# ScalarE makes the first tap of six of Q's eight turns of a depthwise convolution, GpSimd the other three taps of each

## What was changed

ScalarE gets six `tap.0` steps (Q's turns 2 to 7) between its copies of the projections. On GpSimd these turns start with the second tap, after `first_tap[Q]`, and count six increments of `pool_taps` and not seven, so every wait on that semaphore now reads its value from a table. Turns 0 and 1 stay as they were.

```diff
     "scalar": """
-        ... kT.3 kU.3 kC.3 proj.Q.2 proj.Q.3
-        proj.Q.4 pack.3.0 xp exp_set eg.0 proj.Q.5 proj.Q.6 proj.Q.7 proj.V.0 proj.V.1 kroot.0 silu_set silu.Q.0
+        ... kT.3 kU.3 kC.3 proj.Q.2 proj.Q.3 tap.0.2 tap.0.3
+        proj.Q.4 pack.3.0 tap.0.4 xp exp_set eg.0 proj.Q.5 tap.0.5 proj.Q.6 proj.Q.7 tap.0.6 tap.0.7
+        proj.V.0 proj.V.1 kroot.0 silu_set silu.Q.0
...
+POOL_DONE = {}
+for b in POOL_TURNS[Q]:
+    POOL_DONE[b] = max(POOL_DONE.values(), default=0) + N_POOL_TAPS - (b in FIRST_TAPS[Q])
...
             if b in POOL_TURNS[s]:
-                engine.wait_ge(pool_taps, N_POOL_TAPS * (POOL_TURNS[s].index(b) + 1))
+                engine.wait_ge(pool_taps, POOL_DONE[b])
...
             def convolve(s, b):
-                at, pair = N_POOL_TAPS * POOL_TURNS[s].index(b), slice(2 * b, 2 * b + 2)
-                turn = STAGED.index((s, b))
-                acc = chan_q[:, pair, :]
-                pool.wait_ge(staged, turn + 1)
-                for back in range(TAPS):
+                pair, acc, turn = slice(2 * b, 2 * b + 2), chan_q[:, 2 * b:2 * b + 2, :], STAGED.index((s, b))
+                before = max((POOL_DONE[i] for i in POOL_TURNS[s][:POOL_TURNS[s].index(b)]), default=0)
+                at = POOL_DONE[b] - 2 * (TAPS - 1)
+
+                def times(back, to):
                     first = TAPS - 1 - back
-                    dst = shifted[:, (back + 1) % 2] if back else acc
-                    if back == 1 and at:
-                        pool.wait_ge(pool_taps, at)
-                    if back == 3:
-                        pool.wait_ge(pool_taps, at + 3)
-                    pool.tensor_tensor(dst, raw_q[:, pair, first:first + P],
+                    pool.tensor_tensor(to, raw_q[:, pair, first:first + P],
                                        w_conv[:, s, pair, first:first + 1].broadcast_to([P, 2, P]),
                                        ALU.mult).then_inc(pool_taps, 1)
-                    if back:
-                        pool.wait_ge(pool_taps, at + 2 * back)
-                        pool.tensor_tensor(acc, acc, dst, ALU.add).then_inc(pool_taps, 1)
+
+                if b in FIRST_TAPS[s]:
+                    pool.wait_ge(first_tap[s], FIRST_TAPS[s].index(b) + 1)
+                else:
+                    pool.wait_ge(staged, turn + 1)
+                    times(0, acc)
+                for back in range(1, TAPS):
+                    made = shifted[:, (back + 1) % 2]
+                    if back == 1 and before:
+                        pool.wait_ge(pool_taps, before)
+                    if back == 3:
+                        pool.wait_ge(pool_taps, at + 2)
+                    times(back, made)
+                    pool.wait_ge(pool_taps, at + 2 * back - 1)
+                    pool.tensor_tensor(acc, acc, made, ALU.add).then_inc(pool_taps, 1)
```

More of the change, by code:

```diff
@@ new lines @@
+    "scalar": """xnT gates proj.K.0 proj.K.1 proj.K.2 at.0 at.1 gcb.0 at.2 proj.K.3 at.3 gcb.1 gcb.2 proj.K.4 gcb.3 silu_set silu.K.0 proj.K.5 proj.K.6 silu.K.1 silu.K.2 proj.K.7 silu.K.3 silu.K.4 proj.Q.0 kT.0 kC.0 kU.0 kU.1 proj.Q.1 kT.1 silu.K.5 kC.1 silu.K.6 silu.K.7 kT.2 kU.2 kC.2 kT.3 kU.3 kC.3 proj.Q.2 proj.Q.3 tap.0.2 tap.0.3 proj.Q.4 pack.3.0 tap.0.4 xp exp_set eg.0 proj.Q.5 tap.0.5 proj.Q.6 proj.Q.7 tap.0.6 tap.0.7 proj.V.0 proj.V.1 kroot.0 silu_set silu.Q.0 silu.Q.1 tap.2.0 proj.V.2 proj.V.3 silu.Q.2 tap.2.1 tap.2.2 tap.2.3 silu.Q.3 proj.V.4 proj.V.5 exp_set eg.1 eg.2 egl kroot.1 qT.0 proj.V.6 proj.V.7 tap.2.4 tap.2.5 tap.2.6 silu_set z.0 tap.2.7 z.1 z.2 z.3 silu.Q.4 place.3 place.2 LM.0.0 LM.0.1 qT.1 silu.Q.5 silu.Q.6 MY.0.0 silu.V.0 silu.Q.7 silu.V.1 MY.0.1 wsum.0 vT.0.0 vT.0.1 qT.2 LM.1.0 LM.1.1 silu.V.2 LM.0.2 LM.0.3 wsum.1 silu.V.3 MY.0.2 MY.1.0 MY.0.3 MY.1.1 LM.1.2 silu.V.4 LM.1.3 silu.V.5 vT.1.0 vT.1.1 vT.2.0 MY.1.2 wsum.2 vT.2.1 MY.1.3 st.0 silu.V.6 qT.3 st.1 silu.V.7 exp_set eg.3 yo.0 yo.1 vT.3.0 vT.3.1 o.0 o.1 fac.0 st.2 fac.1 st.3 oT.0 oT.1 yo.2 yo.3 o.2 fac.2 o.3 fac.3 oT.2 oT.3""",
@@ L488, in _ @@
                        "fours": (fours_step, N_FOURS), "preset": (y_preset, 3), "consts": (consts_ready, 3),
-                       "clear": (m_cleared, 1), "proj": (pool_taps, N_POOL_TAPS)}
+                       "clear": (m_cleared, 1)}
             def settle(i):
@@ L498, in settle @@
                     pool.wait_ge(lifted[before[1]], 2)
+                    return
+                if before[0] == "proj":
+                    pool.wait_ge(pool_taps, POOL_DONE[before[2]])
                     return
```

## What the kernel has to compute

```python
mixed = jnp.concatenate([q.reshape(b, s, -1), k.reshape(b, s, -1), v.reshape(b, s, -1)], axis=-1)
x = jnp.pad(jnp.transpose(mixed, (0, 2, 1)), ((0, 0), (0, 0), (KC - 1, 0)))      # KC = 4
y = jax.lax.conv_general_dilated(x, conv_weight[:, None, :], (1,), 'VALID',
                                 dimension_numbers=('NCH', 'OIH', 'NCH'), feature_group_count=conv_weight.shape[0])
y = jnp.transpose(jax.nn.silu(y), (0, 2, 1))
core = chunk_gated_delta_rule(qh, kh, vh, g, beta)
core = gated_rmsnorm(core, z, norm_weight)
return core.reshape(b, s, HV * DV) @ W_out
```

## The kernel as it stood

| what | value |
|---|---|
| time, median of 3 runs | 150.72 us (150.44 to 150.99) |
| the profiled execution: time | 150.7 us |
| the profiled execution: span of the slowest core (core 4) | 149.0 us |
| spans of the eight cores | 147.5 to 149.0 us |
| mean granted TensorE clock of the cores | 0.965 to 0.977 |
| busy: TensorE, VectorE, ScalarE, GpSimd | 134.9, 121.4, 115.3, 75.1 us |
| chain that ended last: TensorE, ScalarE, VectorE | 47%, 36%, 9% of the span |

### Profiler output for the unedited kernel

One profiled execution on the slowest core, in us unless ns is written; L12 is line 12 of the kernel. 1 busy time (PEld: TensorE's weight loads), 2 busy tenths in 40 slices (PEclk: granted clock), 3 DMA queues, 4 the chain that ended last, 5 costly groups with the idle time before them and its releaser, 6 DMA issues.

```text
span 149.0 us, 3325 instructions; the slowest of 8 cores (147.5 to 149.0 us)
## 1 busy us (share of the span) xinstructions
PE 134.9 (91%) x1084; PEld 118.8 (80%) x1084; DVE 121.4 (82%) x365; ACT 115.3 (77%) x347; POOL 75.1 (50%) x124
## 2 busy tenths in 40 slices
PE   7899999798999999999559999779999999999990
PEld 7878786597998888843159999579999999888980
DVE  0637998899699999999999579999469698497663
ACT  3134799999996569999999999999788955721981
POOL 7743999459988999999970490840011000000000
PEclk9999999999999999999985699968999999999999
DMA  3792762733103755451008980000044000000000
GB/s 113 166 310 84 225 204 24 265 138 67 74 4 141 165 177 170 129 156 56 0 0 284 235 328 7 0 4 0 2 133 154 1 0 4 0 0 0 4 0 35
DMA packets 3888, 14.38 MB, mean 97 GB/s; under 512 B 416, under 2 KB 928, under 8 KB 3488
## 3 DMA queue, kind: packets, MB, share of 16 engines
q1 hardware_dynamic: 3872, 14.17, 31.3%
HBM read 14.04 MB, written 0.13 MB: 95 GB/s over the span
## 4 chain that ended last, share of the span: by engine, by line
PE 47%; ACT 36%; DVE 9%; issue 4%; DMA 2%; DVEq 0%; ACTq 0%
PE work L636 9%; PE proj L602 8%; PE pair L636 8%; DVE chan_k L361 5%; PE proj L820 5%; ACT chan_v L907 4%; PE proj L636 4%; ACT L1046 3%; PE work L654 3%; ACT ffn_low L1111 2%; DMA x_sb<-in_x 2%; ACT chan_k L907 2%; ACT raw_v L919 2%; ACT L1048 2%; ACT Lneg L1002 2%
## 5 line engine op out<-in xcount | busy, mean ns | idle before, releaser
L602 PE MATMUL proj<-yo,w_raw 128*128 128x256 f32 (+1 forms) x192 | 37.8, 348 | 1.5 <-DVE chan_k L361 1.4
L602 PEld LDWEIGHTS proj<-yo,w_raw 128*128 128x128 f32 x192 | 31.4, 190 | 6.0 <-DVE chan_k L361 2.4
L361 DVE SCALAR_TENSOR_TENSOR chan_v<-raw_v,small,chan_v 128x255 f32<-128x255 f32 (+2 forms) x48 | 23.0, 551 | 0.1
L361 DVE SCALAR_TENSOR_TENSOR chan_k<-proj,small,chan_k 128x255 f32<-128x255 f32 (+2 forms) x48 | 19.0, 474 | 1.2 <-ACT chan_k L907 1.1
L479 POOL TENSOR_TENSOR chan_q<-chan_q,eg 128x512 f32<-128x512 f32 x4 | 7.5, 1876 | 23.5 <-PE pair L654 12.5
L456 POOL TENSOR_TENSOR chan_q<-chan_q,shifted 128x256 f32<-128x256 f32 x24 | 17.6, 733 | 1.9
L451 POOL TENSOR_TENSOR shifted<-raw_q,small 128x256 f32<-128x256 f32 x24 | 14.9, 622 | 0.0
L1172 DVE TENSOR_TENSOR pair<-prod,pair 128x110 f32<-128x110 f32 (+30 forms) x56 | 12.2, 260 | 0.2
L1167 DVE TENSOR_TENSOR prod<-lb,pair 128x110 f32<-128x110 f32 (+30 forms) x56 | 12.0, 251 | 0.3
L907 ACT ACTIVATE chan_k<-proj,small 128x256 f32<-128x256 f32 x16 | 6.6, 472 | 3.6 <-PE proj L602 3.6
L602 PE MATMUL proj<-w_raw,yo 128*128 128x512 f32 x16 | 7.6, 605 | 1.3 <-ACT zs L1057 1.1
(11 more groups left out here) (297 smaller groups left out, 381.7 us busy)
## 6 DMA issues: line engine op xcount, KB each, us to landing
w_raw<-in_w_pieces SPq DMA_DIRECT2D x16, 512.0 KB, 4.3
ffn_raw<-in_w_ffn SPq DMA_DIRECT2D x3, 1024.0 KB, 11.2
w_o<-in_w_out SPq DMA_DIRECT2D x4, 512.0 KB, 4.8
x_sb<-in_x SPq DMA_DIRECT2D x1, 256.0 KB, 3.5
small<-in_small SPq DMA_DIRECT2D x1, 144.5 KB, 3.2
out<-x_sb SPq DMA_DIRECT2D x1, 128.0 KB, 1.7
```

The costliest lines, as they stand in the source:

```text
L361: engine.scalar_tensor_tensor(out=acc, in0=src, scalar=w_conv[:, s, h, TAPS - 1 - back:TAPS - back], in1=acc, op0=ALU.mult, op1=ALU.add).t ...
L602: ins = pe.matmul(ps, a, b, start=(i == 0), stop=(i == len(terms) - 1))
```

## Timing with the edit

The kernel needs nearly the same time, 0.42% more.

| what | before | after |
|---|---|---|
| time, median of 22 runs each | 150.69 us (150.13 to 151.06) | 151.27 us (150.66 to 153.12) |
| ratio | | 1.0042, 95% interval 1.0025 to 1.0058 |
| span of the slowest core | 149.0 us (core 4) | 149.5 us (core 7) |
| ScalarE, GpSimd, VectorE busy | 115.3, 75.1, 121.4 us | 118.6, 71.4, 119.9 us |

The kernel is slower by 0.4%: by the interval, 0.4 to 0.9 us. ScalarE is busy for 3.3 us more, GpSimd for 3.7 us less.

The account below looks back on a forecast made before the run. The chain was taken to run mostly through ScalarE from 54 to 97 us, then TensorE. Only turn 4's tap counted: 150.72 + 0.5 = 151.2 us, range 150.3 to 151.9 us.

Parts of the forecast that it names:

- GpSimd doesn't bound the kernel there: GpSimd's last turn of Q ends at 76.07 us, while ScalarE asks for it only with its silu at 81.5 us.
- GpSimd would finish Q 3.4 us sooner: Six first products removed from GpSimd, 0.57 us apart, so Q is done about 3.4 us earlier, near 72.7 us.
- the loads of the feed-forward weights would start earlier for nothing: Loads behind GpSimd's Q start some 2 us sooner; no step of ScalarE waited for them, so worth nothing.
- the taps of turns 2 and 3: On ScalarE, 0.55 us a turn, they fall into the 1.65 us of idle time before Q's turn 4 is copied.
- Those of turns 5 to 7: On ScalarE, they fall mostly into the 1.52 us of idle time before the first copy of V.
- the delay goes through the bank of Q's turn 5 to TensorE: Turn 4's tap delays ScalarE's copy of Q's turn 5, so TensorE's V projections start 0.5 us late; VectorE's inversion has room.
- The size: Turn 4's tap doesn't fit into ScalarE's idle time; 0.5 us late, carried through ScalarE's full stretch to TensorE at 97 us.
- The way to the other side: Joining stage, 75 to 85 us: clock shift and VectorE/ScalarE relief regain a microsecond, giving 150.2 us; chance of over 0.3% faster 0.15.

## Looking back

### Why the forecast of half a microsecond more was right

The main cause is one step. ScalarE's first tap of Q's turn 4, two scaled 128x128 copies, stands on the path to ScalarE's copy of Q's turn 5 out of PSUM; that copy frees the bank in which TensorE projects V's turn 0, and TensorE now stands still for it for 0.69 us, where the two projections had been 0.10 us apart. The copy, the projections of V and everything up to ScalarE's placing of the inverted blocks come 0.58 us later on every core, and the kernel's median rose by 0.58 us (150.69 to 151.27, ratio 1.0042, interval 1.0025 to 1.0058, which is 0.4 to 0.9 us). That the median rose by just the 0.58 us is in part chance, as the interval is that wide. With this one tap alone moved to ScalarE the kernel took 151.30 us beside 150.58; with all six turns' taps there but put into ScalarE's idle time it took 150.73, ratio 0.9999.

Point by point:

- That GpSimd doesn't bound the kernel there: right. It finished Q 3.0 us sooner, and with the loss taken away (all taps in ScalarE's idle time) that relief was worth nothing (0.9999, interval 0.9977 to 1.0021).
- That GpSimd would finish Q 3.4 us sooner, six first products at 0.57 us each: too much, it was 3.0 us. From one turn's start to the next it took 4.31 us where it had taken 4.71, so a turn saved 0.40 us. The product that now stands first in a turn waits in the code for the last sum of the turn before (it starts 0.15 us behind the end of that sum), and the dropped product had started 0.05 us ahead of that end. The time of the kernel didn't depend on it.
- That the loads of the feed-forward weights would start earlier for nothing: borne out. They were issued 1.7 us sooner (28.5 us behind ScalarE's copy of Q's turn 4 in place of 30.2, on the profiled cores; about 2 us had been said), and the kernel with all taps in idle time, which had GpSimd's early end too, gained nothing.
- That the taps of turns 2 and 3 fit into the 1.65 us of idle time ahead of the copy of Q's turn 4: right, 0.49 us of it was left. Those of turns 5 to 7 were said to fit "mostly" into the 1.52 us ahead of the copy of V's turn 0: that idle time was used up and the copy came 0.26 us later than with turn 4's tap alone (6.80 us behind the copy of Q's turn 4, not 6.54). The next idle time took that up: ScalarE still had 0.89 us left before V's turn 1, and V's turn 1 came late by turn 4's 0.58 us and no more.
- That the delay goes through the bank of Q's turn 5 to TensorE, and not through VectorE's loop: right. With the tap behind `xp` and `eg.0`, still ahead of that copy, the kernel took 151.36 us, ratio 1.0059; `xp` was on time. With two turns' taps ahead it took 151.84, ratio 1.0085, TensorE's wait grew to 1.28 us, and the loop started behind its transpose as ever.
- The size: the term was 0.5 us and the delay 0.58, so it was short by 0.08 us. Most of this (0.05 us) is rounding: the forecast had worked out 0.55 us for a turn, from four scaled copies out of PSUM in 1.12 us, and then added 0.5. The rest is the price of a copy: a turn's pair, which reads SBUF, took 0.59 us up to the start of the next instruction, 0.29 us a copy, where those out of PSUM took 0.25 us each from start to start (85.01 us to 86.01 for four in the kernel before). Whether the source makes that difference no run shows.
- The way to the other side, that the joining of the blocks might win a microsecond by the clock or by VectorE's relief: it didn't come. TensorE's granted clock fell all the same (0.76 and 0.55 in 75 to 80 and 80 to 85 us on the slowest core after, 0.74 and 0.57 before), and in the kernel with all taps in idle time it was at half speed, 1.2 GHz, in 78 to 82 us too.

The Trainium skill's page "ScalarE: Activation LUTs", section "What ACT_TABLE_LOAD costs", puts an ACTIVATE at 186 ns plus 0.833 ns per element, 93 ns more for a scale that is a pointer, and an overlap of 93 ns back to back. An estimate by that page is 386 ns for a tap and, with the overlap, 0.59 us for a turn; the trace agrees (396 ns, the median of twelve, and 0.59 us).

What became of VectorE's relief: GpSimd's earlier end made V's first 18 taps on VectorE shorter, here on core 4 before and core 7 after,

```profile
73.26 9.39 DVE L361 SCALAR_TENSOR_TENSOR chan_v<-raw_v,small,chan_v 128x255 f32<-128x255 f32 x18
```

```profile
73.53 7.83 DVE L353 SCALAR_TENSOR_TENSOR chan_v<-raw_v,small,chan_v 128x255 f32<-128x255 f32 x18
81.79 0.62 DVE L1330 STREAM_TRANSPOSE X<-M 32x128 f32<-32x128 f32 x2 [0.43 <-ACT M L1084]
84.75 0.69 DVE L1301 TENSOR_TENSOR attnT<-work,attnT 128x512 f32<-128x512 f32 x1 [2.34 <-PE work L638]
```

They take 1.6 us less and end 1.5 us sooner, counted from ScalarE's copy of Q's turn 4. The brackets show where that went: VectorE now waits 0.43 us for ScalarE and 2.34 us for TensorE. Before, it had no wait ahead of that transpose, and 0.67 us ahead of the sum behind it. ScalarE and TensorE set the time there, and both are 0.58 us late.

### What to carry to other kernels

Work moved from an idle engine's list into a busy one costs what it delays the next step that another engine stands still for, not its sum: here 3.5 us were moved (six turns of 0.59 us), 0.58 us of them stood ahead of such a step, and about as much arrived at the end (0.4 to 0.9 us). Before placing such work, mark the waits in the receiving engine's timeline: a slot is free when a wait comes behind it and ahead of the next step that another engine needs at once. Handing something over isn't enough to make a step dear. Turn 5's tap stood ahead of ScalarE's copies of Q's turns 6 and 7, which free banks too, and cost nothing, as TensorE was still at the projection before; the copy of turn 5 was the one that TensorE stood still for. Relief of an engine that nobody waits for was worth nothing by itself here.

### What the runs showed of the hardware

VectorE's taps of V, which read two operands from SBUF, ran far slower beside GpSimd's taps of Q. Before, VectorE, 73.2 to 76.2 us, with GpSimd's taps going on (columns: duration in ns as minimum, median, maximum; starts; forms), and after that GpSimd's list had gone quiet, in the changed kernel:

```profile
L361 DVE SCALAR_TENSOR_TENSOR chan_v<-raw_v,small,chan_v x4: 619/883/941, 73.3 to 75.4; 128x255 f32<-128x255 f32 x2, 128x254 f32<-128x254 f32 x2
```

```profile
L353 DVE SCALAR_TENSOR_TENSOR chan_v<-raw_v,small,chan_v x17: 464/467/473, 74.6 to 80.9; 128x254 f32<-128x254 f32 x6, 128x253 f32<-128x253 f32 x6, 128x255 f32<-128x255 f32 x5
```

883 ns beside GpSimd's taps, 467 alone: that is where the 1.6 us between 9.39 and 7.83 come from. The one tap that the second row leaves out ran beside GpSimd's placing of blocks and took 1130 ns. The kernel with turn 4's tap alone on ScalarE, in which GpSimd was nearly as late as before, has the long time again (core 1):

```profile
72.78 9.21 DVE L353 SCALAR_TENSOR_TENSOR chan_v<-raw_v,small,chan_v 128x255 f32<-128x255 f32 x18
```

GpSimd's operations grew less, but they grew: products from 0.61 to 0.79 us, sums from 0.73 to 0.79 us, and one sum in that last kernel to 1.00 us. The Trainium skill's page "SBUF — State Buffer", section "Who interferes with whom", says that a VectorE instruction with two inputs in SBUF contends with a GpSimd instruction that reads SBUF; these rows agree. No run here tried to make use of it.
